# A new order of every engine's instructions, and new PSUM banks, in a two-layer graph attention kernel

### What is the reference?

```python
x = _layernorm(x + _L0_gnn_ref(x, adj, L0_gnn_W, L0_gnn_a), axis=-1)
x = _layernorm(x + _L1_gnn_ref(adj, x, W1, att_src1, att_dst1, b1, W2, att_src2, att_dst2, b2), axis=-1)
# _L0: Wh = h @ W; e = leaky_relu(Wh@a1 [i] + Wh@a2 [j], 0.2); masked by adj; softmax over j
#      return elu(softmax @ Wh)
# _L1: mask = adj > 0 or diagonal; two gat_layers, 4 heads of 128 (concatenated, elu), then 1 head of 256
#      xl = x @ W; e = leaky_relu(asrc[s] + adst[d], 0.2), masked; attn = softmax over s; out = attn^T @ xl + bias
# x (32, 256, 256) f32, adj (32, 256, 256) int32
```

### What was edited?

The lists of calls of GpSimd, ScalarE, VectorE and TensorE are put in another order, and the banks in the calls are other ones. The calls themselves are the same, but that the two halves of C's projection of t1, t2 are added in another order in some tiles (`first` is on the other half). The functions and the list of loads are unchanged. The diff, cut to the parts that the text below speaks of:

```diff
 # GpSimd
+            split_weights(B)
             diagonal(t0)
-            split_weights(B)
             rstd_first(t0)
             normalise_first(t0)
+            split_columns(B)
             finish_b1()
-            split_columns(B)
             rstd_first(t1)
             normalise_first(t1)
+            diagonal(t1)
             split_weights(C)
...
 # ScalarE
-            copy_row(A, 1, 0, t1)
-            elu_exp_first(0, 5, t0)
-            elu_exp_first(1, 1, t0)
-            relu_first(0, 5, t0)
-            relu_first(1, 1, t0)
-            values(A, 0, 0, 3, t2)
-            values(A, 1, 0, 6, t2)
-            copy_row(A, 0, 4, t1)
+            elu_exp_first(0, 1, t0)
+            elu_exp_first(1, 4, t0)
+            copy_row(A, 0, 3, t1)
+            relu_first(0, 1, t0)
+            relu_first(1, 4, t0)
+            copy_row(A, 1, 5, t1)
+            values(A, 1, 0, 7, t2)
+            values(A, 0, 0, 6, t2)
+            elu_exp_first(1, 2, t1)
             leaky_both(A, 6, t2)
...
 # VectorE
-            residual_exp(1, 7, t1)
-            make_gate_a(t3)
+            residual_exp(1, 2, t1)
             residual_exp(0, 5, t1)
-            residual_sum(1, 7, t1)
+            residual_sum(1, 2, t1)
             residual_sum(0, 5, t1)
             score_columns(B, 1, (2, 3), 17)
+            make_gate_a(t3)
...
 # TensorE
-            project_a(0, 0, t3)
-            project_a(1, 2, t3)
-            transpose_row(A, 1, 1, t2)
-            transpose_row(A, 0, 7, t2)
-            spread(A, 0, 0, t3)
-            transpose_x1(5, t0)
-            weigh(A, 1, 3, t2)
-            weigh(A, 0, 6, t2)
-            transpose_row(A, 0, 1, t3)
-            project(1, 0, 7, t0)
-            project(0, 0, 5, t0)
-            project(0, 1, 7, t0)
+            project_a(1, 1, t3)
+            project_a(0, 3, t3)
+            transpose_row(A, 1, 0, t2)
+            transpose_row(A, 0, 2, t2)
+            transpose_x1(6, t0)
+            spread(A, 0, 4, t3)
+            weigh(A, 0, 2, t2)
+            weigh(A, 1, 0, t2)
+            project(1, 0, 1, t0)
+            project(0, 0, 6, t0)
+            project(0, 1, 3, t0)
+            transpose_row(A, 1, 1, t3)
...
 # GpSimd, VectorE, TensorE: the calls at the very end, other banks alone
             rstd(t2)
             normalise(t2)
...
-            weigh(C, 0, 2, t3)
-            weigh(C, 1, 0, t3)
+            weigh(C, 0, 1, t3)
+            weigh(C, 1, 7, t3)
```

More of the change, by code:

```diff
@@ L375, in _ @@
             scale(2, t1)
+            sum_weights()
             scale(3, t1)
-            sum_weights()
             low_c(0, t0)
+            rstd_first(t3)
             split_columns(C)
-            rstd_first(t3)
             normalise_first(t3)
             low_c(1, t0)
+            low_c(1, t1)
             low_c(0, t1)
             scale(3, t2)
-            low_c(1, t1)
             diagonal(t3)
+            scale(2, t2)
             scale(1, t2)
-            scale(2, t2)
             scale(0, t2)
-            scale(1, t3)
             scale(3, t3)
@@ L394, in _ @@
             scale(0, t3)
+            scale(1, t3)
             scale(2, t3)
+            low_c(1, t2)
             low_c(0, t2)
-            low_c(1, t2)
             rstd(t1)
@@ L525, in _ @@
             load_table()
-            values(A, 0, 0, 7, t0)
+            values(A, 0, 0, 2, t0)
             values(A, 1, 0, 4, t0)
-            leaky_both(A, 6, t0)
-            copy_vectors("B0", 3)
-            values(A, 1, 0, 4, t1)
+            leaky_both(A, 0, t0)
+            copy_vectors("B0", 5)
+            values(A, 1, 0, 3, t1)
+            exp_row(A, 0, t0)
             exp_row(A, 1, t0)
-            exp_row(A, 0, t0)
-            values(A, 0, 0, 2, t1)
+            values(A, 0, 0, 4, t1)
@@ L568, in _ @@
[L568 to L585 removed]
+            values(A, 1, 0, 1, t3)
@@ new lines, in _ @@
+            values(A, 0, 0, 3, t3)
+            copy_row(A, 0, 2, t2)
+            copy_row(A, 1, 0, t2)
+            high_b(6, t0)
+            round_columns(B)
+            leaky_both(A, 4, t3)
+            elu_exp_first(0, 2, t2)
+            relu_first(0, 2, t2)
+            exp_row(A, 1, t3)
+            elu_exp_first(1, 0, t2)
+            round_weights(C)
+            relu_first(1, 0, t2)
+            exp_row(A, 0, t3)
+            leaky(0, 4, t0)
+            copy_row(A, 1, 1, t3)
+            high_b(6, t1)
@@ L586, in _ @@
+            leaky(1, 7, t0)
+            exp(0, t0)
+            leaky(2, 2, t0)
+            exp(1, t0)
+            leaky(3, 0, t0)
+            exp(2, t0)
+            copy_row(A, 0, 1, t3)
+            weights_copy(0, 2, t0)
+            leaky(2, 4, t1)
+            exp(3, t0)
+            leaky(0, 7, t1)
+            weights_copy(1, 2, t0)
+            high_b(1, t2)
+            leaky(1, 3, t1)
+            weights_copy(2, 0, t0)
             exp(0, t1)
-            leaky(3, 3, t1)
+            exp(2, t1)
@@ L588, in _ @@
             exp(1, t1)
[L589 to L592, removed]
-            exp(3, t1)
[L594 to L599, removed]
+            elu_exp_first(1, 5, t3)
+            leaky(3, 7, t1)
+            relu_first(1, 5, t3)
+            elu_exp_first(0, 6, t3)
@@ L600, in _ @@
+            weights_copy(0, 3, t1)
+            relu_first(0, 6, t3)
+            elu_exp(0, 4, t0)
+            exp(3, t1)
+            weights_copy(1, 7, t1)
             high_c(0, t0)
+            elu_exp(1, 1, t0)
+            weights_copy(2, 4, t1)
             round_columns(C)
[L602 to L605, removed]
+            elu_exp(0, 0, t1)
+            leaky(3, 6, t2)
             high_c(1, t0)
+            leaky(2, 4, t2)
@@ L607, in _ @@
+            elu_exp(1, 1, t1)
+            leaky(1, 3, t2)
+            high_b(6, t3)
+            high_c(1, t1)
+            exp(3, t2)
+            leaky(0, 2, t2)
             high_c(0, t1)
-            leaky(2, 0, t2)
-            elu_exp(1, 1, t1)
-            high_b(3, t3)
             exp(1, t2)
-            leaky(0, 5, t2)
-            exp(3, t2)
-            high_c(1, t1)
+            leaky_both(C, 4, t0)
             exp(2, t2)
-            leaky_both(C, 7, t0)
+            exp_row(C, 1, t0)
@@ L617, in _ @@
+            leaky(3, 7, t3)
+            exp_row(C, 0, t0)
             exp(0, t2)
-            exp_row(C, 0, t0)
-            exp_row(C, 1, t0)
+            copy_row(C, 1, 4, t0)
+            leaky(0, 3, t3)
+            copy_row(C, 0, 5, t0)
+            exp(3, t3)
+            exp(0, t3)
             leaky(1, 3, t3)
-            copy_row(C, 0, 0, t0)
-            leaky(3, 6, t3)
-            copy_row(C, 1, 4, t0)
+            weights_copy(1, 6, t2)
+            weights_copy(2, 7, t2)
+            leaky(2, 1, t3)
@@ L624, in _ @@
             exp(1, t3)
[L625 to L632, removed]
-            weights_copy(1, 5, t3)
[L634 to L638, removed]
+            weights_copy(0, 6, t2)
+            exp(2, t3)
@@ L639, in _ @@
+            leaky_both(C, 4, t1)
+            elu_exp(0, 3, t2)
+            weights_copy(0, 1, t3)
+            exp_row(C, 0, t1)
+            elu_exp(1, 0, t2)
+            weights_copy(2, 7, t3)
+            weights_copy(1, 5, t3)
+            copy_row(C, 0, 1, t1)
+            high_c(1, t2)
+            exp_row(C, 1, t1)
             high_c(0, t2)
[L640 to L643, removed]
+            elu_exp(1, 2, t3)
@@ L644, in _ @@
+            copy_row(C, 1, 0, t1)
             elu_exp(0, 6, t3)
-            elu_exp(1, 3, t3)
+            high_c(1, t3)
             high_c(0, t3)
-            high_c(1, t3)
-            copy_row(C, 1, 1, t1)
-            leaky_both(C, 6, t2)
+            leaky_both(C, 3, t2)
             exp_row(C, 0, t2)
             exp_row(C, 1, t2)
-            copy_row(C, 0, 0, t2)
-            copy_row(C, 1, 7, t2)
-            leaky_both(C, 1, t3)
+            copy_row(C, 0, 7, t2)
+            copy_row(C, 1, 5, t2)
@@ L655, in _ @@
+            leaky_both(C, 2, t3)
             exp_row(C, 0, t3)
             exp_row(C, 1, t3)
-            copy_row(C, 0, 3, t3)
-            copy_row(C, 1, 0, t3)
+            copy_row(C, 0, 2, t3)
+            copy_row(C, 1, 7, t3)
             normalise_row(0, t3)
@@ L846, in _ @@
             t0, t1, t2, t3 = graphs
-            score_columns_a(0, 0)
+            score_columns_a(0, 3)
             score_columns_a(1, 7)
             make_gate_a(t0)
-            least_row(A, 1, 6, t0)
-            least_row(A, 0, 6, t0)
+            least_row(A, 0, 0, t0)
+            least_row(A, 1, 0, t0)
             make_gate_a(t1)
             score_columns(B, 0, (0, 1), 5)
+            inverse_sum(A, 0, 1, t0)
+            least_row(A, 0, 0, t1)
             least_row(A, 1, 0, t1)
-            inverse_sum(A, 0, 5, t0)
-            least_row(A, 0, 0, t1)
+            inverse_sum(A, 1, 4, t0)
             score_columns(B, 0, (2, 3), 9)
             make_gate_b(t0)
-            inverse_sum(A, 1, 1, t0)
             score_columns(B, 1, (0, 1), 13)
```

(320 more changed lines are left out.)

133 lines of the change are left out of this document (10 added, 123 removed).

### What did one profiled run look like?

The page is one execution under the profiler, slowest core; times in us unless marked ns, Lnnn a source line. Parts: engine busy times, 40 slices in busy tenths (PEclk is TensorE's granted clock), DMA queues, the critical chain, the costliest instruction groups (busy, mean ns, idle before and its releaser), DMA issues.

```text
span 97.5 us, 2002 instructions; the slowest of 8 cores (95.7 to 97.5 us)
## 1 busy us (share of the span) xinstructions
PE 87.2 (89%) x540; PEld 75.8 (78%) x540; DVE 70.4 (72%) x305; ACT 75.5 (77%) x208; POOL 50.2 (51%) x96
## 2 busy tenths in 40 slices
PE   5598989998899998999999999999999999998700
PEld 5496756785789697899998899999988899984500
DVE  0052074999989997999899969889575268838761
ACT  3200499989998999999999999999999992387020
POOL 4000000298759379448798941995845550170580
PEclk9999999999999999999999999999999999999995
DMA  1768998899700000000000000000030000003033
GB/s 34 251 156 265 311 294 260 255 295 284 239 0 3 0 0 0 0 3 7 0 3 0 0 0 0 7 0 0 7 103 4 7 0 0 0 0 108 0 105 110
DMA packets 8298, 7.59 MB, mean 78 GB/s; under 512 B 472, under 2 KB 8032, under 8 KB 8288
## 3 DMA queue, kind: packets, MB, share of 16 engines
q1 hardware_dynamic: 8272, 7.47, 25.7%
q10 hardware_dynamic: 16, 0.00, 0.0%
HBM read 6.43 MB, written 1.05 MB: 77 GB/s over the span
## 4 chain that ended last, share of the span: by engine, by line
PE 66%; ACT 14%; DVE 5%; POOL 3%; issue 2%; POOLq 1%; DVEq 0%
PE PS L1140 14%; PE PS L1090 12%; PE PS L1130 9%; PE PS L1077 9%; PE PS L1112 7%; ACT PS L442 5%; PE PS L1063 5%; PE PS L1102 5%; PE PS L1119 3%; ACT probB L461 3%; PE PS L1149 1%; ACT probA L468 1%; POOL y L328 1%; ACT WhB L422 1%; ACT probTA L482 1%
## 5 line engine op out<-in xcount | busy, mean ns | idle before, releaser
L335 POOL TENSOR_SCALAR probB<-probB,rdenB 128x256 f32<-128x256 f32 x32 | 15.5, 500 | 12.2 <-DVE rdenB L735 12.1
L461 ACT ACTIVATE probB<-probB,aminB 128x256 f32<-128x256 f32 x32 | 16.5, 539 | 0.0
L1140 PE MATMUL PS<-probTB,VB 128*128 128x256 f32 x64 | 15.6, 382 | 0.0
L442 ACT ACTIVATE PS<-PS,VB 128x256 f32<-128x256 f32 x32 | 13.2, 472 | 0.3 <-PE PS L1102 0.3
L708 DVE CUSTOM_DVE_ANT_0 probB<-PS,gate_bc 128x256 f32<-128x256 f32 x32 | 12.1, 417 | 1.7 <-ACT PS L442 1.6
L1140 PEld LDWEIGHTS PS<-probTB,VB 128*128 128x128 f32 x64 | 11.3, 190 | 1.5 <-ACT probTB L474 0.2
L302 POOL TENSOR_SCALAR_AFFINE_SELECT gate_bc<-gate_bc 128x128 bf16<-128x128 bf16 x8 | 2.3, 305 | 16.3 <-DVE gate_bc L702 16.3
L1077 PE MATMUL PS<-WhB,inhB 128*128 128x260 f32 x32 | 9.9, 311 | 0.2 <-DVE inlB L763 0.2
L1090 PE MATMUL PS<-WhC,inhC 128*128 128x258 f32 x32 | 9.7, 302 | 0.0
L1112 PE MATMUL PS<-ident,probB 128*128 128x128 f32 x64 | 9.3, 273 | 0.3 <-ACT probTB L474 0.3
L1063 PE MATMUL PS<-WA,xTin 128*128 128x258 f32 x32 | 8.8, 425 | 0.3 <-DVE prodA L670 0.3
(11 more groups left out here) (109 smaller groups left out, 245.2 us busy)
## 6 DMA issues: line engine op xcount, KB each, us to landing
xTin<-x_t SPq DMA_DIRECT2D x4, 256.0 KB, 6.6
adj_in<-adj SPq DMA_DIRECT2D x4, 256.0 KB, 6.2
xres<-x SPq DMA_DIRECT2D x4, 256.0 KB, 7.5
adjT_in<-adj_t SPq DMA_DIRECT2D x4, 256.0 KB, 8.4
out<-y SPq DMA_DIRECT2D x3, 256.0 KB, 2.2
WB<-L_gnn_W SPq DMA_DIRECT2D x2, 256.0 KB, 8.0
WC<-L_gnn_W SPq DMA_DIRECT2D x1, 512.0 KB, 8.9
WA<-L_gnn_W SPq DMA_DIRECT2D x1, 256.0 KB, 3.5
```

The source lines that it names most:

```text
L335: last = pool.tensor_scalar(p, p, B.rden[t.at][:, k, h:h + 1], 1.0, ALU.mult, ALU.mult)
L442: return nc.scalar.activation(PS[b][:, o:o + N], PS[b][:, 0:N], ACT.Prelu, bias=L.V[t.slot][:, k, h, 1:2], alpha=SLOPE)
L461: last = nc.scalar.activation(p, p, ACT.Exp, bias=B.amin[t.at][:, k, h:h + 1], scale=-1.0, accum_out=den[t.at][:, k, h:h + 1])
L1140: last = nc.tensor.matmul(PS[b][:, o:o + N], B.V[t.slot][:, k, h, 2:B.F + 2], B.probT[h][t.slot][:, k, :], start=(k == 0), stop=(k == NT - 1))
```

### How fast was the old version?

| what | us |
|---|---|
| median of 3 runs (lowest, highest) | 99.68 (99.09, 99.72) |
| profiled execution: its own time | 99.32 |
| profiled execution: span of the slowest core (1) | 97.5 |
| spans of the eight cores | 95.7 to 97.5 |
| TensorE busy in that span | 87.2 (89%) |
| ScalarE, VectorE, GpSimd busy | 75.5, 70.4, 50.2 |

### What did the forecast say?

TensorE was taken to bound the kernel; of 4.6 us of its gaps ahead of 38.0 us a fifth to a quarter, 1.0 us, would go: 99.7 - 1.0 = 98.7 us, range 97.0 to 100.4.

### Faster or slower?

The kernel now needs 0.64% less time.

| what | before | after |
|---|---|---|
| median, 20 runs each | 99.51 us | 98.92 us |
| ratio, 95% interval | | 0.9936 (0.9913 to 0.9960) |
| profiled execution: its own time | 99.32 us | 98.82 us |
| profiled execution: span of its slowest core (core 1) | 97.5 us | 97.1 us |
| TensorE busy in that span | 87.2 us | 85.8 us |

The new order is 0.64% faster: 0.0064 x 99.51 = 0.64 us, with an interval from 0.4 to 0.9 us. Times in this document are medians of all runs, while ratios and their intervals leave out slow runs, in which one die took over 1% longer at a lower clock or the time was over 1.5% above the fastest, and are missing where almost all runs were slow. The page of the kernel after, its first lines: busy time by engine, then busy tenths in 40 slices.

What follows compares the result with a forecast made beforehand.

Steps and rivals of the forecast that it cites:

- those 51 us: From 38.0 to 88.86 us: TensorE busy without a gap at full clock, so the change could only open gaps.
- The gaps ahead of 38 us: Between 7.78 and 38.0 us: some 6 us of TensorE gaps, 4.6 us of them open to change, 1.0 us won.
- The mask of t3: Ahead of 38 us: this 0.60 us leaves the chain before t1's sums, behind which t2's transposes waited 0.40 us.
- The end: Last 8.6 us, from the last matmul through VectorE and GpSimd: same order as before, nothing to win.
- The way to the other side: ScalarE, full mid-kernel, falls behind TensorE's calls; three or four new 0.3 to 0.5 us gaps: 101.0 us; slower over 1%: 0.20.

Runs made afterwards that it cites:

- the six joins: New order then old, and old then new, joined at 47 us (100.46, 99.78 us), at 38 us (99.44, 99.32 us) and at 60 us (103.98, 104.97 us).

### Why was the prediction right in the time and wrong in the place?

**The main cause.** The new order is 0.59 us faster by the medians (99.51 to 98.92 us, ratio 0.9936, interval 0.9913 to 0.9960), because TensorE waits less. It has the same 76.0 us of work in both kernels; its lag, the elapsed time less that work at full pace, taken as the median of the cores, is 0.59 us less, counted behind the first 12 us of its work. This is the sum of three parts: 0.92 us less of waits up to 24 us of work (22 to about 36 us of the span), 0.79 us more up to 34 (about 47 us of the span), and 0.47 us less behind that. So 0.13 us of the gain lie ahead of 47 us and 0.47 behind.

Those 0.47 us come from four waits of 0.08 to 0.24 us at 48 to 78 us that the old order has and the new one lacks: three are for copies of ScalarE, two directly and one through VectorE's low part, and one of 0.11 us is for a PSUM bank. They follow the lists: with the old calls behind 38 us they were there (growth of the lag from 34 to 70 us of work 0.61 to 0.65 us in three kernels), with the new ones they were not (0.14 to 0.20 us in three).

But no part of the lists has the gain to itself. Old calls up to 38 us and new ones behind it took 0.9995 of the time before (0.9967 to 1.0023), with 0.08 us less of lag: the late waits were gone, but the new calls brought a wait of 0.50 us for a low part, as in the new kernel. New calls up to 38 us with old ones behind took 1.0021 (0.9977 to 1.0065), with 0.23 us less of lag. And the new kernel with one mask moved back had 0.56 us of its 0.59 us of lag back, although the four late waits stayed away. So the gain needs the early part and the late one. Which single call frees the late waits was not tried, nor was the share of the new banks apart from the order, and one of the four waits is for a bank.

**The time.** 98.7 us was forecast, from 99.7 less 1.0; the median is 98.92 us, and the gain is 0.6 us by the 20 runs of each. That is within the range, and within the 1% either way to which the prediction gave less chance (0.32) than to a larger gain (0.48). That the time came out so near is in part luck: most of the gain that was left at the end came from where nothing was to be won.

**"No order of calls can shorten those 51 us."** This is the step that failed. The stretch from 38 to 89 us was read as free of gaps, as TensorE is busy for 10.00 of 10.00 us in windows of its middle. The same chain gives 2.39 us for 18 matmuls at 57.89 us, where 12 take 1.43 at 42.81 us, or 2.15 for 18: a wait of 0.24 us inside a busy window. Busy time joins matmuls that overlap in their modelled ends, 0.28 us long and issued every 0.12, so it hides waits up to about 0.16 us, and shortens longer ones. The Trainium skill, Perfetto Trace Analysis, section Identifying the Most-Contended Engine, says that the busy share of matmuls "is not a good measure of how close you are to roofline"; the trace agrees, with 0.61 us of waits between 47 and 83 us, where TensorE counts as busy all the time. Summing work at full pace and taking it from the elapsed time, as the prediction did for the first 30 us, would have shown the late ones too.

**The gaps ahead of 38 us.** About 6 us of gaps were found between 7.78 and 38.0 us and 1.0 us was taken as won. The new order was 0.92 us ahead at 24 us of TensorE's work, just ahead of the last wait of this stretch. With that wait counted, and with the one for VectorE's values at 37.2 us that the new order has in its place, 0.64 us were left where 1.0 was taken. A wait of 0.5 us for a low part at 42.6 us then left 0.13. The missed step is that a lead of TensorE lasts only if ScalarE and VectorE come along. From 30.8 to 78 us ScalarE has in the old order no wait of more than 0.07 us. Its waits between 15 and 31 us are 1.05 us in the old order and 1.00 in the new one: one of 0.77 us for an inverse sum and two of 0.1 us took the place of four of 0.2 to 0.4 us. So at 31 us it had lost as much time as in the old order, and TensorE's lead ended in waits for what comes behind ScalarE. The Trainium skill, Perfetto Trace Analysis, section Optimization Strategy, says that the most contended engine can change over a kernel; in the trace of the new kernel the chain goes through ScalarE from 30 to 39.6 us, then VectorE, and from 42.6 us TensorE.

**The mask of t3.** That this mask leaves the chain was named as a part of the gain. In the trace after, the wait of 0.40 us behind it is gone from TensorE's timeline. Moved alone in the old kernel it gave nothing (1.0024, interval 0.9987 to 1.0061), as the minimum that needs the mask then held ScalarE up for 0.4 us in place of 0.2 us. Moved back in the new kernel it cost some 0.4 us by the times (0.9975 of before against 0.9936, with intervals that overlap) and 0.56 us of waits by the trace; ScalarE then waited 0.6 us for a late transpose and had no idle time behind it to make that up. The same move is worth nothing in one list and, by the trace, nearly the whole gain in the other.

**The end.** The prediction placed the last matmul at 88.86 us. That is the end of the weighing of t2's values; the last matmuls, of t3, start until 91.7 us, beside the normalisation of t2. Nothing hung on it: behind 70 us of work the lag grows by 1.40 us in the old and 1.41 in the new order, and by 1.41 in every kernel with a mixed order.

**The way to the other side**, new waits of 0.3 to 0.5 us behind ScalarE in the middle of layer B that make the kernel slower, was real in part: the new kernel has two waits of 0.5 to 0.6 us of lag at 37.2 and 42.6 us (0.42 and 0.26 us in the timeline). They end with VectorE's values and low part, not with ScalarE. They took back most of the early lead and did not turn the result.

### What carries over to other kernels?

Where two or three engines are each full in turn, keep an account for each of them of elapsed time less work at full pace; a busy share of 100% hid waits of 0.1 to 0.2 us here that add up, and a gap closed on one engine counts only as far as the engine that is full next starts earlier too. Test a move in the list that it is meant for: one mask was worth 0.0 us in the old list and 0.4 to 0.6 us in the new one. Lists joined at a point where both have done the same calls are not a clean experiment: behind four of the six joins here stood waits of 0.8 to over 5 us in sum, so look at the lag up to the cut and behind it, not at the whole time.

### What was not expected of the hardware?

The waits repeat from core to core closely once the first loads are in: the four of the old order between 48 and 78 us have each a standard deviation of 0.013 us or less over the eight cores, while the time to 12 us of TensorE's work, with the landings, differs by 0.9 us from run to run. So a difference of 0.1 us that no timing here could show (intervals of 0.25 to 0.6% either way) can be read off the trace of one execution.

In these traces TensorE's change from f32 to fp32r matmuls costs nothing in sum. The first fp32r matmul starts 0.028 us after the last f32 one, not 0.109 or 0.217, and the next one 0.08 or 0.19 us late, which cancels; a group's duration taken from one side of such a change is off by that much.
